# Table clears in the key counting stage, biases added by VectorE, and two node types in one product of 512 columns

**Trace summary.** How to read it: one execution, slowest core, us unless ns; L and a number is a source line. 1 busy time by engine, 2 the same in 40 slices (tenths; PEclk the granted TensorE clock), 3 DMA queues, 4 the chain that set the end, 5 groups by cost and what they waited for, 6 DMA issues and landing times. The chain is left out here.

```text
span 10740.3 us, 106204 instructions
## 1 busy us (share of the span) xinstructions
PE 6627.4 (62%) x24956; PEld 4437.1 (41%) x24956; DVE 5511.9 (51%) x19025; ACT 2078.0 (19%) x6913; POOL 4519.2 (42%) x4341
## 2 busy tenths in 40 slices
PE   0633333364959699679866376699565465385538
PEld 0222222253936496446434243565343343233425
DVE  1855555493333422244355755422576676896633
ACT  0000000010002110110200000033476476242002
POOL 0266666554016200530077376000574574254746
PEclk9999999999959796779966566799676677696558
DMA  8122222133808450640477356000565465463237
GB/s 360 36 51 51 51 51 48 29 126 100 285 21 288 147 233 2 204 135 21 201 205 209 81 158 147 21 12 9 141 184 133 126 187 139 138 191 78 47 99 241
DMA packets 825030, 1338.70 MB, mean 125 GB/s; under 512 B 320588, under 2 KB 619335, under 8 KB 801534
## 3 DMA queue, kind: packets, MB, share of 16 engines
q1 hardware_dynamic: 544642, 825.16, 22.8%
q0 software_dynamic: 252784, 482.93, 18.9%
q10 hardware_dynamic: 27072, 24.80, 0.7%
HBM read 1009.98 MB, written 322.44 MB: 124 GB/s over the span
## 5 line engine op out<-in xcount | busy, mean ns | idle before, releaser
L2059 POOL DMA_INDIRECT edge_cells<-graph_place_merged,graph_place_cell x416 | 658.8, 1584 | 465.0 <-DMA edge_cells<-graph_place_merged,graph_place_cell 348.8
L2086 PE MATMUL graph_place_sums<-graph_addend,graph_place_same 128*128 128x2 f32 x832 | 231.9, 348 | 962.8 <-issue 821.9
L2086 PEld LDWEIGHTS graph_place_sums<-graph_addend,graph_place_same 128*128 128x128 f32 x832 | 208.3, 311 | 1172.2 <-issue 1057.7
L353 POOL IOTA f_gate_ranks<- 128x8 int32 (+2 forms) x4 | 0.6, 138 | 1414.2 <-POOLq L172 1404.5
L2640 PE MATMUL l_sums_acc<-l_sums_term,l_sums_hot 128*128 128x257 f32 x928 | 413.9, 598 | 195.4 <-issue 188.2
L2432 PE MATMUL l_scores_own_q<-l_scores_q_in,l_scores_hot 128*128 128x256 f32 x928 | 387.6, 575 | 210.0 <-DVE l_scores_product L2453 98.1
L2628 POOL DMA_INDIRECT l_sums_v_in<-value_rows,l_source_rows x464 | 445.7, 960 | 147.5 <-issue 97.0
L2420 POOL DMA_INDIRECT l_scores_k_in<-key_rows,l_source_rows x464 | 442.3, 953 | 150.2 <-issue 131.8
L2061 POOL DMA_INDIRECT order_table<-graph_records,graph_place_place x416 | 410.3, 986 | 126.8 <-issue 126.8
L3061 PE MATMUL l_0p_acc<-l_0p_term,l_0p_hot 128*128 128x264 f32 x928 | 364.4, 533 | 86.4 <-ACT l_0p_term L3111 39.2
L3061 PE MATMUL l_1p_acc<-l_1p_term,l_1p_hot 128*128 128x264 f32 x928 | 364.3, 533 | 84.0 <-ACT l_1p_term L3111 36.4
(11 more groups left out here) (949 smaller groups left out, 18175.7 us busy)
## 6 DMA issues: line engine op xcount, KB each, us to landing
l_sum_block_in<-edge_cells SPq DMA_DIRECT2D x25, 3200.0 KB, 11.9
l_sum_rows<-edge_cells SPq DMA_DIRECT2D x25, 3200.0 KB
edge_cells<-graph_zero_run SPq DMA_DIRECT2D x78, 1024.0 KB, 23.9
graph_place_rows<-order_key_rows SPq DMA_DIRECT2D x104, 768.0 KB, 4.1
l_2s_count_in<-edge_cells SPq DMA_DIRECT2D x150, 512.0 KB, 4.4
order_place_rows<-order_key_rows SPq DMA_DIRECT2D x16, 2048.0 KB
order_part<-l_sums_total SPq DMA_DIRECT2D x232, 132.0 KB, 2.6
order_part<-l_0p_total SPq DMA_DIRECT2D x232, 132.0 KB, 2.8
```

The source lines that it names most:

```text
L2059: pool.indirect_dma_start(out=table, out_offset=bass.IndirectOffsetOnAxis(ap=cell[:, n % 3, k:k + 1], axis=0), in_=merged[:, n % 3, k, :], ...
L2086: nc.tensor.matmul(sums[n % 2][:, 2 * k:2 * k + 2], same[:, c % (2 * RING), :], lanes.addend[:, c, :], start=True, stop=True).then_inc(sum ...
```

**Starting point.**

| | before |
|---|---|
| median of 3 runs | 10735.6 us (10730.25 to 10743.94) |
| the profiled execution | 10742.02 us, span 10740.3 us |
| TensorE, VectorE, GpSimd, ScalarE busy | 62%, 51%, 42%, 19% of the span |
| mean granted TensorE clock | 0.812 |
| 78 fills of edge_cells, 1024 KB each, issue to landing | median 23.9 us |
| products that count keys in the first counting stage | 416 in 143.05 us |

**Reference program.**

```python
# layer 0, graph: the linear stage "l0_linear"
h = jax.nn.relu(h @ W + b)
# layer 1, graph: "l1_head1" and "l1_head2"
h = jax.nn.relu(h7 @ W1 + b1)
out = h @ W2 + b2
# expert layers 0, 1, 2: the gates (16, 8 and 8 experts; layer 1 has two biases)
gate_logits = x @ gate_w + gate_b
gate_logits = x_flat @ Wg + bg + bias
w = jax.nn.softmax(feat @ Wr + br, axis=-1)
# layer 2, graph: four times (key, query, value, out), with 4 node types
def typed_linear(x, node_type, W, b):
    out = jnp.zeros((x.shape[0], W.shape[2]), dtype=x.dtype)
    for t in range(W.shape[0]):
        y = x @ W[t] + b[t]
        out = jnp.where((node_type == t)[:, None], y, out)
    return out
```

**Modification.** The zero fills of the two tables leave `read_edges` and are issued by SyncE inside `key_starts` of the first graph. `key_starts` makes the low one-hot tiles of four columns with one comparison. Linear stages and gates drop the bias product; the bias is loaded into all partitions and VectorE adds it, in one more operation. `typed_linear` multiplies by the weights of two node types at once (512 columns) and has the bias product in PSUM banks of its own.

```diff
 linear_nodes
-        b = sb("bias", [1, width]) if bias is not None else None
+        b = sb("bias", [P, width]) if bias is not None else None
...
-                    sp.dma_start(b[0:1, :], bias.rearrange("(o m) -> o m", o=1)).then_inc(loaded, 16)
+                    sp.dma_start(b[:, :], bias.partition_broadcast(P)).then_inc(loaded, 16)
...
-                                                start=(c == 0), stop=(b is None and c == KC - 1))
-                    if b is not None:
-                        last = nc.tensor.matmul(acc[:, t % 4, 0:width], st.ones_row[0:1, 0:P], b[0:1, :],
-                                                start=False, stop=True)
+                                                start=(c == 0), stop=(c == KC - 1))
...
+                if b is not None:
+                    dve.wait_ge(loaded, 32)
 gate_nodes
-                    for k in range(len(biases)):
-                        last = nc.tensor.matmul(acc3[:, t, :], st.ones_row[0:1, 0:P], b[0:1, k, :],
-                                                start=False, stop=(k == len(biases) - 1))
...
+                for k in range(len(biases)):
+                    link(nc.vector.tensor_tensor(logits[:, :, :], logits[:, :, :], b[:, k, :].unsqueeze(1).to_broadcast([P, TILES, E]), ALU.add))
 relu_into
-        return nc.vector.tensor_scalar(dst[:, t, :], psum, 0.0, None, ALU.max)
+        link(nc.vector.tensor_tensor(dst[:, t, :], psum, bias_rows[:, :], ALU.add))
+        return nc.vector.tensor_scalar(dst[:, t, :], dst[:, t, :], 0.0, None, ALU.max)
 added_to
-        return nc.vector.tensor_tensor(dst[:, t, :], dst[:, t, :], psum, ALU.add)
+        link(nc.vector.tensor_tensor(dst[:, t, :], dst[:, t, :], psum, ALU.add))
+        return nc.vector.tensor_tensor(dst[:, t, :], dst[:, t, :], bias_rows[:, :], ALU.add)
 typed_linear
-        acc = ps("acc", [P, 2, TYPES, 2, D])
+        acc = ps("acc", [P, 2, TYPES, D])
+        shift = ps("shift", [P, 2, 512])
...
-                    for k in range(TYPES):
+                    for k in range(0, TYPES, 2):
                         for c in range(KC):
-                            last = nc.tensor.matmul(acc[:, t % 2, k, 0, :], st.aT[:, c, t * P:(t + 1) * P], w[:, k, c, :],
-                                                    start=(c == 0), stop=(c == KC - 1))
+                            last = nc.tensor.matmul(acc[:, t % 2, k:k + 2, :].rearrange("p k d -> p (k d)"), st.aT[:, c, t * P:(t + 1) * P],
+                                                    w[:, c, k:k + 2, :].rearrange("p k d -> p (k d)"), start=(c == 0), stop=(c == KC - 1))
 key_starts
+            if clear is not None:
+                @block.sync
+                def _(sp):
+                    clear(sp)
...
-                    pe.wait_ge(hots, 2 * c + 2)
+                    pe.wait_ge(lows_hot, c // PER + 1)
+                    pe.wait_ge(hots, c + 1)
...
-                    nc.vector.tensor_scalar(hot_low[:, c % RING, :], iota_b[:, 0:P], low[:, c:c + 1], None, ALU.is_equal).then_inc(hots, 1)
+                    if c % PER == 0:
+                        if c >= RING:
+                            dve.wait_ge(counted, c - RING + PER)
+                        nc.vector.tensor_tensor(hot_low[:, c % RING:c % RING + PER, :], iota_b[:, 0:P].unsqueeze(1).to_broadcast([P, PER, P]),
+                                                low[:, c:c + PER].unsqueeze(2).to_broadcast([P, PER, P]), ALU.is_equal).then_inc(lows_hot, 1)
 read_edges
-                sp.wait_ge(zero_ready, 1)
-                for table in zero_tables:
-                    cells = table.rearrange("(p r) f -> p (r f)", p=P)
-                    for at in range(0, cells.shape[1], zero_run.shape[1]):
-                        n = min(zero_run.shape[1], cells.shape[1] - at)
-                        sp.dma_start(cells[:, at:at + n], zero_run[:, 0:n]).then_inc(filled, 16)
 read_graph
+        def clear(sp):
+            for t in zero_tables:
...
+                    sp.dma_start(cells[:, at:at + n], zero_run[:, 0:n]).then_inc(filled, 16)
```

More of the change, by code:

```diff
@@ L285, in _ @@
                 link = Chain(dve, chain)
+                if b is not None:
+                    dve.wait_ge(loaded, 32)
                 for t in range(TILES):
                     dve.wait_ge(multiplied, t + 1)
-                    finish(nc, link, t, acc[:, t % 4, 0:width], extra).then_inc(finished, 1)
+                    finish(nc, link, t, acc[:, t % 4, 0:width], extra if b is None else b).then_inc(finished, 1)
 def route_top2(nc, link, v, experts, logits, gates):
@@ L329, in gate_nodes @@
         w = sb("router", [P, KC, E])
-        b = sb("router_bias", [1, 2, E])
+        b = sb("router_bias", [P, 2, E])
         logits = sb("logits", [P, TILES, E])
@@ L348, in _ @@
                 for k, bias in enumerate(biases):
-                    sp.dma_start(b[0:1, k, :], bias.rearrange("(o m) -> o m", o=1)).then_inc(loaded, 16)
+                    sp.dma_start(b[:, k, :], bias.partition_broadcast(P)).then_inc(loaded, 16)
             @block.gpsimd
@@ L361, in _ @@
                     for c in range(KC):
-                        nc.tensor.matmul(acc3[:, t, :], st.aT[:, c, t * P:(t + 1) * P], w[:, c, :],
-                                         start=(c == 0), stop=False)
-                    for k in range(len(biases)):
-                        last = nc.tensor.matmul(acc3[:, t, :], st.ones_row[0:1, 0:P], b[0:1, k, :],
-                                                start=False, stop=(k == len(biases) - 1))
+                        last = nc.tensor.matmul(acc3[:, t, :], st.aT[:, c, t * P:(t + 1) * P], w[:, c, :],
+                                                start=(c == 0), stop=(c == KC - 1))
                 last.then_inc(multiplied, 1)
@@ L757, in relu_into, with finish @@
 def relu_into(dst):
-    def finish(nc, link, t, psum, extra):
-        return nc.vector.tensor_scalar(dst[:, t, :], psum, 0.0, None, ALU.max)
+    def finish(nc, link, t, psum, bias_rows):
+        link(nc.vector.tensor_tensor(dst[:, t, :], psum, bias_rows[:, :], ALU.add))
+        return nc.vector.tensor_scalar(dst[:, t, :], dst[:, t, :], 0.0, None, ALU.max)
     return finish
@@ L1268, in typed_linear @@
         sb, ps, sem = tools(nc, ctx, stage)
-        w = sb("weight", [P, TYPES, KC, D])
+        w = sb("weight", [P, KC, TYPES, D])
         b = sb("bias", [TYPES, D])
-        acc = ps("acc", [P, 2, TYPES, 2, D])
+        acc = ps("acc", [P, 2, TYPES, D])
+        shift = ps("shift", [P, 2, 512])
         loaded, chain, multiplied, finished = sem("loaded"), sem("chain"), sem("multiplied"), sem("finished")
@@ L1279, in _ @@
                 for k in range(TYPES):
-                    sp.dma_start(w[:, k, :, :], weight[k].rearrange("(c p) m -> p c m", p=P)).then_inc(loaded, 16)
+                    sp.dma_start(w[:, :, k, :], weight[k].rearrange("(c p) m -> p c m", p=P)).then_inc(loaded, 16)
             @block.tensor
@@ L1287, in _ @@
                         pe.wait_ge(finished, t - 1)
-                    nc.tensor.matmul(acc[:, t % 2, 0, 1, :], typesT[:, t * P:(t + 1) * P], b[:, :], start=True, stop=True)
-                    for k in range(TYPES):
+                    nc.tensor.matmul(shift[:, t % 2, 0:D], typesT[:, t * P:(t + 1) * P], b[:, :], start=True, stop=True).then_inc(multiplied, 1)
+                    for k in range(0, TYPES, 2):
                         for c in range(KC):
-                            last = nc.tensor.matmul(acc[:, t % 2, k, 0, :], st.aT[:, c, t * P:(t + 1) * P], w[:, k, c, :],
-                                                    start=(c == 0), stop=(c == KC - 1))
+                            last = nc.tensor.matmul(acc[:, t % 2, k:k + 2, :].rearrange("p k d -> p (k d)"), st.aT[:, c, t * P:(t + 1) * P],
+                                                    w[:, c, k:k + 2, :].rearrange("p k d -> p (k d)"), start=(c == 0), stop=(c == KC - 1))
                         last.then_inc(multiplied, 1)
@@ L1298, in _ @@
                 for t in range(TILES):
-                    dve.wait_ge(multiplied, t * TYPES + 1)
-                    link(nc.vector.tensor_copy(dst[:, t, :], acc[:, t % 2, 0, 1, :]))
+                    dve.wait_ge(multiplied, t * (1 + TYPES // 2) + 1)
+                    link(nc.vector.tensor_copy(dst[:, t, :], shift[:, t % 2, 0:D]))
                     for k in range(TYPES):
-                        dve.wait_ge(multiplied, t * TYPES + k + 1)
-                        last = nc.vector.scalar_tensor_tensor(out=dst[:, t, :], in0=acc[:, t % 2, k, 0, :], scalar=type_masks[:, k, t:t + 1],
+                        dve.wait_ge(multiplied, t * (1 + TYPES // 2) + k // 2 + 2)
+                        last = nc.vector.scalar_tensor_tensor(out=dst[:, t, :], in0=acc[:, t % 2, k, :], scalar=type_masks[:, k, t:t + 1],
                                                               in1=dst[:, t, :], op0=ALU.mult, op1=ALU.add)
@@ L1582, in _, with key_starts @@
```

(24 more changed lines are left out.)

**Predicted.** Bounds: key counting waiting for SyncE's zero fills, biased linear stages at clock 0.50, and gate records at 0.25 us each. 10735.6 - 128 (fills) - 155 (linear stages) - 48 (gates) = 10405 us, 8 times in 10 between 10350 and 10465.

**After the run.** The kernel now needs 3.3% less time.

| | before | after |
|---|---|---|
| median | 10737.15 us (10730.25 to 10743.94, 4 runs) | 10378.07 us (10370.99 to 10382.01, 4 runs) |
| ratio | | 0.9665, 95% interval 0.9648 to 0.9682 |
| span of the profiled execution | 10740.3 us | 10380.3 us |
| mean granted TensorE clock | 0.812 | 0.820 |
| VectorE busy, instructions | 5511.9 us, x19025 | 5519.6 us, x18600 |

The change gave 359 us. The traces place it by comparing where each stage begins before and after: the shift grows to 156.6 us at `in_degrees`, is 143.7 us at the first adding DMA of the placing stage, grows by 163 us in the three linear stages and by 53 us in the three gates.

The account below looks back on a forecast made before the run.

Parts of the forecast that it names:

- The three terms: Gains forecast in the whole kernel: moved zero fills net 128 us, three linear stages 155 us, gates 48 us.
- The fills run beneath the counting: Key counting stage: fills issued there from near 76 to 281 us, in_degrees 144 us sooner, net 128 us.
- The give-back: Placing stage's first rows: last fills land some 24 us after issue, ahead on the same queue, giving back about 16 us.
- The linear stages become like the one without a bias: Three linear stages: about 24 us instead of 79 each, VectorE pacing; 108 to 165 us gained, likeliest 155.
- The gates: Gates: 200 of 500 records go at 0.25 us each, 50 us, less 2 for VectorE additions.
- Typed stages and the fourfold comparison worth nothing: Typed stages stream as many columns at full clock, gaining nothing; counting stages' fourfold compare costs as much as four single ones.
- The strongest way to be slower: Four typed stages left at 0.50, doubling 110 us each, linear stages still slow: about 10890 us; slower given 0.03.

**Why the prediction was right.**

The prediction was 10405 us, 10350 to 10465; the kernel took 10378.07 us, 359 us less than before. Two parts of the change made it, and the prediction named both: the zero fills, now issued while the keys are counted, brought the work behind them 143.7 us forward, and the bias added by VectorE took 163 us from three linear stages, where TensorE is now granted 2.4 GHz (a clock of 1.00) after the first few us instead of 1.2 GHz (0.50) throughout, and 53 us from three gates. With the fills put back alone the kernel kept 213.6 us of its gain; with the bias products of linear stages and gates put back alone it kept 150.1 us. The three terms were short by 16, 8 and 5 us, which is nearly the 27 us by which the total was missed. That nothing else shows in the total is luck: smaller gains of 15 us in other stages met 15 us by which stages that the change does not touch were longer in the trace.

**The fills run beneath the counting: right, sized 16 us too small.** The prediction had them start near 76 and end near 281 us, the next stage, `in_degrees`, begin 144 us sooner, 16 us of it given back, net 128. Measured: start 68.25, end 269.51 us, `in_degrees` 156.6 us sooner, 12.8 us given back, net 143.7 us at the first adding DMA. Of the 16 us, 8 are the end of the reading stage: its ScalarE stores took 15.02 us to issue while fills were landing, 6.51 us without them, and 15.09 us again with the fills put back. A duration read beneath a load is not the duration once the load has gone. Another 3 us are the issue of the fills, 201.3 instead of 204.6 us, 3 us the give-back, and the rest the short way from the last fill to the next stage.

**The give-back: nearly right in size (16 us, measured 12.8), right only in part in its reason.** The prediction laid it to rows queued behind fills on the same queue. With the fills issued by ScalarE instead, the wait for the first rows fell from 14.66 to 7.04 us (1.32 before the change), but the first adding DMA came only 3.9 us sooner. So the order in one queue is 3.9 of the 12.8 us; the other 9 are most likely fills still landing, which no run took away. The Trainium skill, "DMA: Bandwidth & Descriptors", section "Issuing engines are not separate DMA queues", says that DMAs run on the same 16 engines and interleave whichever engine issued them; by that rule a second queue should help little. The 3.9 us at the first adding DMA agree with it; the first rows' own wait, shorter by 7.6 us, shows that the place in the queue was not nothing.

**The linear stages become like the one without a bias: right.** Predicted 24 us instead of 79 each and 155 us in all, 8 us short; measured 25 us each, 53.7 + 55.1 + 54.4 = 163.2 us in all. The prediction had VectorE's two operations set the pace at 0.9 to 1.0 us a tile. It was 0.86 us, what TensorE's four records take; VectorE's two took 0.42 + 0.29 us in the two relu stages, and 0.42 + 0.42 us in the third, where the two engines are level. The prediction named two bias records and two gaps a tile beside the 0.50, and took the full clock from the likeness to the stage without a bias; which of them held the clock down it did not say. The runs narrow that. Of the 80 us of a stage, with all its bias products kept but made of 128 rows, 34 to 36 us remained; with the one-row products kept but issued for four tiles together, 39 to 40 us. So about 40 of the 55 us saved per stage are the alternation between one-row and 128-row products, which halved the clock and added a gap at each switch; the remaining 15 are the bias records themselves and the switches between groups. How much is clock and how much is gaps can be estimated from two rows: a tile took 3.15 us before and 1.29 us with six records of 128 rows at full clock; at half the clock these would take 2.58 us, so 1.29 us a tile are the clock and about 0.57 us the gaps. Whether the gaps themselves kept the clock low was not tested apart. The Trainium skill, "TensorE: Matmul & The Clock Gate", section "Part 1: The HAM clock gate", says that the default state is throttled and activity releases it. The trace of the changed kernel agrees: its first linear stage starts at 0.50 and shows 1.00 once its products stream. The trace of the kernel before narrows it: TensorE shows 78.90 us busy of 80 at 0.50, so a high busy share in the profile does not by itself mean the full clock.

**The gates: right, 5 us short.** Predicted 48 us; measured 15.7 + 23.8 + 13.7 = 53 us, at a clock that stayed at 0.50. The estimate took 0.25 us for every record; those left take 0.215 us (21.51 us for 100), so that the products of the three gates went from 122.0 to 64.5 us, 57.5 us less instead of 50. VectorE's additions cost 1.8 us of that, and 2.5 us went to a later first product: the bias is now loaded into 128 partitions. The prediction had no term for that load.

**Typed stages and the fourfold comparison worth nothing: right in the whole.** With both as before the kernel took 10377.0 us. The typed query stage took 110 us with 256 columns a product and 109 us with 512: it streams the same columns, and halving the weight loads (83.08 to 43.52 us busy) took away work that was already hidden. The comparison of four columns is a little cheaper than four single ones: 5.2 us in the first counting stage, which the fills now hide, and 3.3 us in the second, which the prediction put at nothing.

**The strongest way to be slower did not happen.** It had the typed stages fall to 0.50 and the linear stages stay slow; the typed query stage shows 0.98, and the linear stages 0.90 to 0.93.

**What to carry to other kernels.**

A bias by a product with a row of ones is not a small product: between wide ones of 128 rows it cost these stages a third product's columns, a gap at each switch and the full clock. Let the engine that empties PSUM add it where it has time, or group the one-row products, or fill up their rows. A long train of DMA issues at the end of one stage belongs beneath a stage whose engines are busy and whose DMA engines are idle, but count what the next loads then wait for. Doubling the columns of a product gained next to nothing here, where the stream of columns, not the weight load, set the pace.

**What the runs showed of the hardware that was not expected.**

- A stage can show TensorE busy 78.90 us of 80 and be granted 1.2 GHz throughout, with one-row and 128-row fp32 products alternating every two to four records. The same one-row products in groups of eight records left 0.90 to 0.92, and 1.00 after the first 7 us of a stage. Where between these lies the change was not tried.
- The idle time before a weight load at a switch between one and 128 rows was 0.65 us at 1.2 GHz and 0.33 us at 2.4 GHz, and absent when all products had 128 rows.
- The narrow gate products (8 or 16 columns) stayed at 0.50 even without any one-row product, with TensorE busy 21.51 of 22 us. So the one-row products are not the only thing that goes with the low clock.
- Twelve small stores took 15.02 us to issue beside the fills of another queue and 6.51 us without them.
